# The gate of the scan as one stage with its norm, on turned rows

### What does this kernel compute?

```python
_, outs = jax.lax.scan(step, state0, (qs, ks_, vs, gs))
out = jnp.moveaxis(outs, 0, 1).reshape(b, s, d)
mu = out.mean(-1, keepdims=True)
var = out.var(-1, keepdims=True)
out = (out - mu) * jax.lax.rsqrt(var + EPS) * gamma + beta
out = out * jax.nn.silu(x @ Wg)
return out @ Wout
```

### What was edited?

The norm of the scan's result moves into the stage of the gate, as a second instance of the helper `NextNorm` that works group by group. The normalised rows are turned at once; ScalarE applies gamma and beta while it stores them, as a column each (scale and bias). The gate product is made turned (features on partitions, 512 tokens in one matmul), all four groups ahead of the turns, and the gating product is done on turned rows. Gamma and beta are loaded as two columns in the first stage of the program in place of two broadcasts. The diff, without the hunk in which the scan waits for seven loads where it waited for nine, and with the helper's renamed buffers cut:

```diff
@@ -216,14 +216,14 @@
 
 
 
-    def __init__(self, C, S, X, xn, xnT, banks, again=None, columns=None):
+    def __init__(self, C, S, X, xn, xnT, banks, again=None, columns=None, tag="n"):
         self.C, self.X, self.xn, self.xnT, self.banks, self.again, self.columns = C, X, xn, xnT, banks, again, columns
...
@@ -709,7 +709,7 @@
 
     def __init__(self, S):
         self.W = {n: S.sb(n, [P, D]) for n in ("Wq", "Wk", "Wv", "Wf", "Wg", "Wout")}
-        self.gamma, self.beta, self.bf = S.sb("gamma", [P, D]), S.sb("beta", [P, D]), S.sb("bf", [P, 1])
+        self.bf = S.sb("bf", [P, 1])
         self.loaded = S.sem("scan_loaded")
@@ -717,8 +717,6 @@
     for n in G.W:
         sp.dma_start(G.W[n][:, :], I[f"L0_attn_{n}"]).then_inc(G.loaded, 16)
     sp.dma_start(G.bf[:, :], I["L0_attn_bf"].unsqueeze(1)).then_inc(G.loaded, 16)
-    sp.dma_start(G.gamma[:, :], I["L0_attn_gamma"].partition_broadcast(P)).then_inc(G.loaded, 16)
-    sp.dma_start(G.beta[:, :], I["L0_attn_beta"].partition_broadcast(P)).then_inc(G.loaded, 16)
 
 
...
@@ -726,10 +724,9 @@
 
     with Stage(nc, "mix0") as M:
         mixed = M.sb("mixed", [P, NT, D])
-        W, gamma, beta, bf, Wg, Wout = G.W, G.gamma, G.beta, G.bf, G.W["Wg"], G.W["Wout"]
+        W, bf, Wg, Wout = G.W, G.bf, G.W["Wg"], G.W["Wout"]
         with Stage(nc, "scan") as S:
             scan_over_tokens(nc, C, S, G, E, W, bf, xnT, mixed)
-        normalise(nc, C, "mix0_norm", mixed, mixed, gamma=gamma[:, :], beta=beta[:, :])
         gate_and_project(nc, C, X, xn, xnT, mixed, Wg, Wout)
 
 
...
@@ -887,93 +884,100 @@
 
 def gate_and_project(nc, C, X, xn, xnT, mixed, Wg, Wout):
 
+
     G = NT // TPC
     with Stage(nc, "gate") as S:
-        gate = S.sb("gate", [P, NT, D])
-        gated = S.sb("gated", [P, NT, D])
-        gatedT = S.sb("gatedT", [P, TOK])
+        gateT = S.sb("gateT", [P, TOK])
+        readT = S.sb("readT", [P, TOK])
         p_gate = S.ps("p_gate", [P, 2, CH])
-        p_turn = S.ps("p_turn", [P, 2, CH])
+        p_read = S.ps("p_read", [P, 2, CH])
         p_proj = S.ps("p_proj", [P, 2, CH])
         p_norm = S.ps("p_norm", [P, 2, CH])
+        read = NextNorm(C, S, mixed, mixed, readT, [p_read[:, k, :] for k in range(2)], columns=C.mix_columns, tag="r")
         norm = NextNorm(C, S, X, xn, xnT, [p_norm[:, k, :] for k in range(2)])
-        gate_ready, gate_done = S.sem("gate_ready"), S.sem("gate_done")
-        gated_done, turned, turned_stored = S.sem("gated_done"), S.sem("turned"), S.sem("turned_stored")
+        gate_ready, gate_done, gated_done = S.sem("gate_ready"), S.sem("gate_done"), S.sem("gated_done")
         projected, added = S.sem("projected"), S.sem("added")
         with nc.Block() as block:
 
             @block.tensor
             def _(pe):
-                def gates(g):
-                    if g >= 2:
-                        pe.wait_ge(gate_done, g - 1)
-                    for k in range(TPC):
-                        t = g * TPC + k
-                        mm = pe.matmul(p_gate[:, g % 2, k * D:(k + 1) * D], xnT[:, t * P:(t + 1) * P], Wg[:, :],
-                                       start=True, stop=True)
-                    mm.then_inc(gate_ready, 1)
-
-                gates(0)
-                for g in range(G):
-                    if g + 1 < G:
-                        gates(g + 1)
+                def project(g):
                     pe.wait_ge(gated_done, g + 1)
-                    if g >= 2:
-                        pe.wait_ge(turned_stored, g - 1)
-                    for k in range(TPC):
-                        mm = pe.transpose(p_turn[:, g % 2, k * P:(k + 1) * P], gated[:, g * TPC + k, :], C.ident[:, :])
-                    mm.then_inc(turned, 1)
-                    pe.wait_ge(turned_stored, g + 1)
                     if g >= 2:
                         pe.wait_ge(added, g - 1)
                     for k in range(TPC):
                         t = g * TPC + k
-                        mm = pe.matmul(p_proj[:, g % 2, k * D:(k + 1) * D], gatedT[:, t * P:(t + 1) * P], Wout[:, :],
+                        mm = pe.matmul(p_proj[:, g % 2, k * D:(k + 1) * D], readT[:, t * P:(t + 1) * P], Wout[:, :],
                                        start=True, stop=True)
                     mm.then_inc(projected, 1)
+
+                for g in range(G):
                     if g >= 2:
-                        norm.turn(pe, g - 2)
-                for g in (G - 2, G - 1):
+                        pe.wait_ge(gate_done, g - 1)
+                    pe.matmul(p_gate[:, g % 2, :], Wg[:, :], xnT[:, g * CH:(g + 1) * CH], start=True, stop=True
+                              ).then_inc(gate_ready, 1)
+                for g in range(G):
+                    read.turn(pe, g)
+                    if g >= 2:
+                        project(g - 2)
+                norm.turn(pe, 0)
+                project(G - 2)
+                norm.turn(pe, 1)
+                project(G - 1)
+                for g in range(2, G):
                     norm.turn(pe, g)
 
             @block.scalar
             def _(act):
                 for g in range(G):
                     act.wait_ge(gate_ready, g + 1)
-                    act.activation(gate[:, g * TPC:(g + 1) * TPC, :],
-                                   p_gate[:, g % 2, :].rearrange("p (t d) -> p t d", d=D), ACT.Silu).then_inc(gate_done, 1)
-                    act.wait_ge(turned, g + 1)
-                    act.copy(gatedT[:, g * CH:(g + 1) * CH], p_turn[:, g % 2, :]).then_inc(turned_stored, 1)
-                    if g >= 2:
-                        norm.store(act, g - 2)
-                for g in (G - 2, G - 1):
+                    act.activation(gateT[:, g * CH:(g + 1) * CH], p_gate[:, g % 2, :], ACT.Silu).then_inc(gate_done, 1)
+                for g in range(G):
+                    read.store(act, g)
+                for g in range(G):
                     norm.store(act, g)
 
             @block.gpsimd
             def _(pool):
                 for g in range(G):
+                    read.factors(pool, g)
+                for g in range(G):
                     norm.factors(pool, g)
 
             @block.vector
             def _(dve):
-                def apply_gate(g):
+                def gated(g):
+                    at = slice(g * CH, (g + 1) * CH)
+                    dve.wait_ge(gate_done, g + 1)
+                    dve.wait_ge(read.stored, g + 1)
+                    dve.tensor_tensor(readT[:, at], readT[:, at], gateT[:, at], ALU.mult).then_inc(gated_done, 1)
+
+                def add(g):
                     t = slice(g * TPC, (g + 1) * TPC)
-                    dve.wait_ge(gate_done, g + 1)
-                    dve.tensor_tensor(gated[:, t, :], gate[:, t, :], mixed[:, t, :], ALU.mult).then_inc(gated_done, 1)
-
-                apply_gate(0)
-                for g in range(G):
-                    t = slice(g * TPC, (g + 1) * TPC)
-                    if g + 1 < G:
-                        apply_gate(g + 1)
                     dve.wait_ge(projected, g + 1)
                     dve.tensor_tensor(X[:, t, :], X[:, t, :], p_proj[:, g % 2, :].rearrange("p (t d) -> p t d", d=D),
                                       ALU.add).then_inc(added, 1)
                     dve.wait_ge(added, g + 1)
                     norm.count_group(dve, g)
-                    if g:
-                        norm.apply_group(dve, g - 1)
-                norm.apply_group(dve, G - 1)
+
+                for g in range(G):
+                    read.count_group(dve, g)
+                    if g >= 1:
+                        read.apply_group(dve, g - 1)
+                    if g >= 2:
+                        gated(g - 2)
+                    if g >= 3:
+                        add(g - 3)
+                read.apply_group(dve, G - 1)
+                gated(G - 2)
+                add(G - 3)
+                gated(G - 1)
+                norm.apply_group(dve, G - 4)
+                add(G - 2)
+                norm.apply_group(dve, G - 3)
+                add(G - 1)
+                for g in (G - 2, G - 1):
+                    norm.apply_group(dve, g)
 
 
 NEXP = 8
...
@@ -2791,12 +2795,14 @@
         xn = sb("xn", [P, NT, D])
         xnT = sb("xnT", [P, TOK])
         COLUMNS = ("L2_attn_ln_gamma", "L2_attn_ln_beta", "L3_ffn_norm_g", "L3_ffn_norm_b", "L3_ffn_slot_g",
-                   "L3_ffn_slot_b", "L3_attn_lmlg", "L3_attn_theta", "L3_attn_last_conv_init")
+                   "L3_ffn_slot_b", "L3_attn_lmlg", "L3_attn_theta", "L3_attn_last_conv_init",
+                   "L0_attn_gamma", "L0_attn_beta")
         b1, b2 = sb("ffn0_b1", [P, MFF]), sb("ffn0_b2", [D, 1])
         C.scale = sb("scale", [P, 1])
         all_columns = sb("columns", [P, len(COLUMNS)])
         C.columns, C.norm_columns, C.slot_columns = all_columns[:, 0:2], all_columns[:, 2:4], all_columns[:, 4:6]
         C.res_columns = all_columns[:, 6:9]
+        C.mix_columns = all_columns[:, 9:11]
         C.dist = sb("dist", [P, DIST0 + SEQ])
```

(10 more changed lines are left out.)

### Where does the old version spend its time?

One profiled execution on the slowest core, in us unless ns is written; L12 is line 12 of the kernel. 1 busy time (PEld: TensorE's weight loads), 2 busy tenths in 40 slices (PEclk: granted clock), 3 DMA queues, 4 the chain that ended last, 5 costly groups with the idle time before them and its releaser, 6 DMA issues. The chain is left out here.

```text
span 2352.5 us, 38646 instructions
## 1 busy us (share of the span) xinstructions
PE 2014.3 (86%) x13837; PEld 1330.2 (57%) x13837; DVE 1589.2 (68%) x3146; ACT 1303.3 (55%) x2477; POOL 493.5 (21%) x555
## 2 busy tenths in 40 slices
PE   4766564899999983779999999999999988997998
PEld 3554561333333322756666666666666657886888
DVE  7796355888888822556777777777777766457545
ACT  4205242477777761456666666666666655443443
POOL 2001344111221113432222222222222202001000
PEclk9998685799999975879999999999999998998999
DMA  8000114011111001100000000000000004000000
GB/s 177 1 1 1 46 44 142 16 29 29 29 29 34 24 2 45 45 19 2 6 5 6 6 6 8 5 6 5 5 6 8 3 7 121 1 1 1 1 1 19
DMA packets 74057, 55.25 MB, mean 23 GB/s; under 512 B 24559, under 2 KB 65583, under 8 KB 73743
## 3 DMA queue, kind: packets, MB, share of 16 engines
q1 hardware_dynamic: 71374, 47.65, 7.7%
q0 software_dynamic: 2496, 5.13, 0.6%
HBM read 37.51 MB, written 13.93 MB: 22 GB/s over the span
## 5 line engine op out<-in xcount | busy, mean ns | idle before, releaser
L2176 DVE CUSTOM_DVE_ANT_0 mix_h_weights<-mix_h_p_s,mix_h_bias 128x1024 f32<-128x1024 f32 x256 | 313.3, 1224 | 222.7 <-PE mix_h_p_s L2008 172.6
L1682 ACT ACTIVATE mix_a_e<-mix_a_p_e 128x512 f32<-128x512 f32 (+3 forms) x768 | 328.4, 498 | 129.2 <-PE mix_a_p_e L1634 123.7
L2123 ACT ACTIVATE mix_h_weights<-mix_h_weights,mix_h_neg_max 128x1024 f32<-128x1024 f32 x256 | 294.7, 1151 | 94.4 <-DVE mix_h_neg_max L2176 94.2
L2008 PE MATMUL mix_h_p_s<-mix_h_k,mix_h_q 128*128 128x512 f32 x1024 | 333.1, 447 | 2.9 <-POOL mix_h_k L1952 2.9
L1710 DVE TENSOR_REDUCE mix_a_part_max<-mix_a_p_s 128x2 f32<-128x1024 f32 (+1 forms) x256 | 282.7, 1153 | 24.2 <-PE mix_a_p_s L1610 15.7
L2008 PEld LDWEIGHTS mix_h_p_s<-mix_h_k,mix_h_q 128*128 128x128 f32 x1024 | 180.9, 190 | 152.9 <-issue 128.9
L2019 PE MATMUL mix_h_p_t<-ident,mix_h_weights 128*128 128x128 f32 x2048 | 265.5, 272 | 0.3 <-DVE mix_h_turned L2185 0.3
L2019 PEld LDWEIGHTS mix_h_p_t<-ident,mix_h_weights 128*128 128x128 f32 x2048 | 239.3, 141 | 35.9 <-issue 0.8
L2036 PE MATMUL mix_h_p_y<-mix_h_turned,mix_h_V 128*64 128x512 f32 x1024 | 247.7, 605 | 0.0
L2115 ACT COPY mix_h_turned<-mix_h_p_t 128x512 f32<-128x512 f32 x256 | 150.0, 586 | 168.3 <-PE mix_h_p_t L2019 166.6
L1634 PE MATMUL mix_a_p_e<-mix_qs,mix_ks 50*128 50x512 bf16 (+3 forms) x768 | 187.6, 336 | 15.1 <-ACT mix_a_e L1682 10.8
(11 more groups left out here) (584 smaller groups left out, 3596.6 us busy)
## 6 DMA issues: line engine op xcount, KB each, us to landing
ffn_raw<-in_L_ffn_W_dram SPq DMA_DIRECT2D x8, 512.0 KB, 6.5
mix_qs<-mix_q SPq DMA_DIRECT2D x32, 96.0 KB
mix_ks<-mix_k SPq DMA_DIRECT2D x32, 96.0 KB
mix_qs<-mix_q SPq DMA_DIRECT2D x32, 64.0 KB
mix_ks<-mix_k SPq DMA_DIRECT2D x32, 64.0 KB
ffn_wo<-in_L_attn_Wo_dram SPq DMA_DIRECT2D x64, 32.0 KB, 2.0
ffn_wg<-in_L_ffn_Wg_dram SPq DMA_DIRECT2D x4, 512.0 KB, 9.0
ffn_wu<-in_L_ffn_Wu_dram SPq DMA_DIRECT2D x4, 512.0 KB, 8.5
```

Source lines behind the costliest of these rows:

```text
L1682: act.activation(e[:, (m * NG + n) % 3, j % 2 * 2 + j // 2, 0:w], p_e[at % 3][:, 0:w], ACT.Exp).then_inc(e_done, 1)
L2008: mm = pe.matmul(slot[:, keys], q1[u % 2][:, queries], k[u % 2][:, keys], start=(part == 0), stop=stop, skip_group_check=True)
L2123: act.activation(weights[g % 3][:, :], weights[g % 3][:, :], ACT.Exp, bias=neg_max[:, g % 4:g % 4 + 1], scale=-1.0, accum_out=sums[u % 2][ ...
L2176: dve.tensor_tensor_reduce(weights[g % 3][:, :], p_s[t % 2][:, :], bias[u % 2][:, at:at + SEQ], 1.0, 3.0e38, ALU.add, ALU.min, neg_max[:, ...
```

### What were the times without the change?

| what | value |
|---|---|
| median of 3 runs | 2350.88 us (2349.79 to 2351.22) |
| profiled execution, its own time | 2354.28 us |
| its span | 2352.5 us |
| PE, VectorE (DVE), ScalarE (ACT), GpSimd (POOL) busy over the span | 86%, 68%, 55%, 21% |
| mean granted clock of TensorE | 0.925 |
| statistics of one group of four tiles (DVE, L229 and L236) | 0.87 + 0.38 us |
| normalising one group (DVE, L271) | 1.08 us |
| a product or addition over 128x512 (DVE, L962, L970) | 0.69 us |
| turn of one group (PE, L924) at full and at half clock | 0.66, 1.03 us |
| store of a turned group (ACT, L946) | 0.59 us |

### What was expected?

VectorE bounds the first 14.4 us, handovers among four engines the rest. VectorE work 20.1, waits about 7 and tail 6.3 make 33.5 us, a gain of 6; half clock takes about 3, net 3.3: 2347.6 us, range 2344.8 to 2350.2.

### Faster or slower?

Change in run time: -0.17%.

The median of 20 runs went from 2351.43 us (2349.59 to 2356.81) to 2347.82 us (2345.89 to 2350.72): ratio 0.9983, 95% interval 0.9977 to 0.9989. That is 3.6 us, and between 2.6 and 5.4 us by the interval.

The account below looks back on a forecast made before the run.

Parts of the forecast that it names:

- The passes bound the first half: Stretch's first 14.4 us, bound by VectorE: removing eight passes over gamma and beta saves 8 x 0.69 = 5.5 us.
- The gate product and its table load go under the statistics: Start of the new stage: both run beside the norm's statistics; the stage boundary before them, about 0.8 us, goes.
- The clock falls in the middle: From the stretch's middle on, PE at half clock: 0.45 us more a turn, 0.7 a projection, three pairs, about 3 us.
- Seven microseconds of waits and handovers at the full clock: Up to the last addition: about 7 us of waits on four turn-and-projection pairs (0.66 and 1.16 us) and on handovers.
- the tail: From the last addition to the stretch's last store: unchanged at 6.3 us.
- VectorE's own work up to the last addition: Statistics, normalisations, products and three additions on VectorE: together 20.1 us.
- Each addition waits for its turn and its projection: Before each addition: it still waits for a turn, 0.66 us, and a projection, 1.16 us at the full clock.
- The strongest way to the other side: Half clock from the start, gate products twice 3.76 us, every pair dear: stretch 41.6 us, kernel 2353; chance of slower 0.05.

### Why the prediction came out right, and the steps that did not

The prediction was 2347.6 us, a gain of 3.3; 2347.82 was measured, a gain of 3.6. The main cause of the outcome is that gamma and beta left VectorE, which was worth 5.8 us, and that the new second half gave nearly half of it back. In it every addition waits for a turn and a projection at half clock, and each projection stands behind a turn that it doesn't need. Leaving the eight passes over gamma and beta out of the old kernel alone shortens the stretch (from the norm's first statistics to the last store before the next block) from 39.55 to 33.72 us, by 5.8; the change, which has them off VectorE too, takes 36.41. So all the rest of the change together costs 2.7 us. It need not: with the clock kept up by extra products the changed kernel's stretch takes 30.87 us, and with two projections moved ahead of two turns in TensorE's queue 29.55.

**The passes bound the first half: right.** 5.5 us were put on them, 5.8 measured by leaving them out of the old kernel and 5.0 by putting as many back into the new one, where the clock came back for the last pair and saved 0.8. ScalarE applies gamma and beta for 0.78 us a store in place of 0.59, and the first product waits for nothing through it. The Trainium skill, "ScalarE: Activation LUTs", section "What ACT_TABLE_LOAD costs", gives about 93 ns for each operand that is a column; here two columns cost 0.19 us, so the trace agrees.

**The gate product and its table load go under the statistics: right.** They run from 166.92, 3.89 us for all four groups at the full clock. With the stage parted in two again the stretch takes 41.18 us, 4.8 more; in that the gate product also ran at half clock, so what the overlap alone gives is not parted from the clock.

**The clock falls in the middle: right, and its size too small.** It fell at about 175.0, with TensorE idle, and stayed at half. Three pairs of turn and projection at 1.15 us were counted, which is 3.45 and was written as about 3 us. All four pairs ran at half clock, 2.83 us each against 1.55 with the clock kept up by extra products, which shortened the stretch by 5.5 us, to 30.87. The Trainium skill, "TensorE: Matmul & The Clock Gate", section "What's actually happening", names two levels of the clock, 1.2 and 2.4 GHz; the granted 0.50 and 1.00 and the projections of 1.92 and 1.06 us agree.

**Seven microseconds of waits and handovers at the full clock: too large.** This mis-sized term hid the last one. With the clock kept up VectorE waits 0.2 us ahead of the first normalisation and 5.4 ahead of the additions, 5.6 in all, and half clock adds 5.1 (the other 0.4 of the 5.5 lie in the tail, whose last turn was at half clock before too). So 7 and 3 us were put where 5.6 and 5.1 were measured: 10 for 10.7. VectorE's own work up to the last addition took 19.4 us where 20.1 were summed, and the tail 6.3 as said. The errors cancel, and that the sums agree to 0.1 us is luck: 36.4 us were summed (20.1 + 7 + 6.3 + 3) and 36.4 measured (19.4 + 10.7 + 6.3).

**Each addition waits for its turn and its projection: taken as given, and it is not.** Each projection had all it needed (the third group's from 182.24 us, and it ran at 189.12), but stood in TensorE's queue behind a turn that waits for VectorE; for the third and fourth it was a turn of the next norm, which the old kernel had behind the projection. With both projections ahead of those turns the stretch takes 29.55 us, 6.9 less, and the waits ahead of the additions fall from 10.5 to 3.8 us. About 5.8 of that is the order (two waits of 2.92 us; an estimate from the trace, in which the third group's projection ran at half clock and was still 1.9 us early), most of the rest is the clock, which came back in part. The prediction's sum had no term for it, and so called the waits the price of the stage.

**The strongest way to the other side**, half clock from the start, did not come: the clock was still full when the gate product began, 1.8 us after the scan's last sum.

What the turned gate product is worth by itself was not tried; at the full clock it took 3.89 us for four groups, where a group of the old one took 1.06.

### What carries over to other kernels?

Before a stage is fused with the next, ask what density of TensorE work is left in it: the old gate stage, with gate products among its turns and projections, held the full clock for 17 us, and the new one, which had done them early, lost it until extra products filled its gaps. For each wait of the bounding engine, look at what stands ahead of its producer in the producer's queue; here two turns of the next norm, each placed ahead of a projection that was ready, were worth 6.9 us with the clock that they cost, more than the whole change took away. Two traces of one kernel can differ by microseconds outside the stretch that was changed, so compare the stretch.

### What did the runs show of the hardware?

- TensorE stayed at half clock (granted 0.50) from 175.0 to 204 us of the changed kernel, with bursts of 2.8 us at half rate parted by gaps of 3.1 to 3.7 us. In the old gate stage the granted clock was 1.00 from about 185.4 to 202.5.
- The moment at which the clock falls differs from one execution to the next of the same kernel: from 58 to 60 us the granted clock was 1.00 in one trace of the kernel before and 0.50 in the other, and the same eight matmuls began 0.4 us apart and the turns behind them 1.4 us apart. The scan after them ended 1.5 us apart.
- A matmul queue filled with about nine small products in each gap (2.17 us) delayed no turn or projection, and made each of those shorter by 0.5 and 0.9 us.
